# One folded weight matrix in place of two layers of a DLRM tower (float32, one core)

## The edit

The product of W (pairs by 256, `w_pairs_sb`) and the first 256 rows of W_top1 (`w1z_sb`) is formed once on the chip, as seven jobs in the last units of tile 0: two jobs turn the two halves of W (four transposes each), four jobs form one block of 124 rows of the product each (two matmuls of 128 rows by 512 columns), and one job carries the bias b through W_top1 (eight matmuls of one column). ACT copies each result out of `job_ps`. The result, `w_joined`, has four blocks of 124 rows; rows 124 to 127 of each block hold four of the 16 context rows of W_top1, and the same rows of `pij_t` (now two buffers) hold the context of the tile, loaded by SP. The stage that formed z, its two ACT (or ACT and DVE) additions, and the separate matmuls of the context are gone: a tile's first top layer is now 16 matmuls, where z and that layer were 8 and 12. The jobs of the tail have new places. At the end, the first three blocks are added to h1 ahead of the last sums, and four matmuls of the last block follow. The 96 loads of W, which stood behind all other loads, now stand six behind each chunk of the kernel's loads.

```diff
@@ -1,4 +1,5 @@
 from contextlib import ExitStack
+from itertools import islice
@@ -11,6 +12,9 @@
+CTX_BLOCK = CTX // BLOCKS
+assert BLOCK + CTX_BLOCK == 128
@@ -185,9 +189,13 @@
 NEXT_TILE_FROM = 28
-TAIL_PARTS = {5: (0, 0, 4), 9: (1, 0, 2), 10: (1, 2, 4), 11: (1, 4, 6), 12: (1, 6, 8), 16: (2, 0, 3), 17: (2, 3, 6),
-              18: (2, 6, 9), 19: (2, 9, 12), 23: (3, 0, 2), 24: (3, 2, 4), 25: (3, 4, 6), 26: (3, 6, 8), 31: (4, 0, 2)}
-TAIL_STEPS = (BLOCKS, D1 // 128 * BLOCKS, H1 // 128 * 3, H2 // 128 * 4, H2 // 128)
+TAIL_PARTS = {5: (0, 0, 4), 9: (1, 0, 3), 10: (1, 3, 6), 11: (1, 6, 9), 12: (1, 9, 12), 13: (1, 12, 16),
+              18: (2, 0, 2), 19: (2, 2, 4), 20: (2, 4, 6), 21: (2, 6, 8), 26: (3, 0, 2)}
+TAIL_STEPS = (BLOCKS, H1 // 128 * BLOCKS, H2 // 128 * 4, H2 // 128)
...
+JOIN_AT = {31: ("turn", 0), 32: ("turn", 1), 33: ("join", 0), 35: ("join", 1), 36: ("join", 2), 37: ("join", 3),
+           38: ("bias", 0)}
 JOB_LAG = 2
@@ -210,13 +218,15 @@
             found.append(("rows", of, group))
+    if tile == 0 and u in JOIN_AT:
+        found.append(JOIN_AT[u])
     if tile > 0 and u in TAIL_PARTS:
...
 def signals(job):
-    return job[0] == "rows" or job[4] == TAIL_STEPS[job[2]]
+    return job[0] != "tail" or job[4] == TAIL_STEPS[job[2]]
@@ -291,17 +301,17 @@
         pij = [sb(f"pij{h}", [ROWS, PAIRS]) for h in range(2)]
-        pij_t = sb("pij_t", [BLOCK, BLOCKS, ROWS])
-        z_t = sb("z_t", [128, D1 // 128, ROWS])
+        pij_t = [sb(f"pij_t{h}", [128, BLOCKS, ROWS]) for h in range(2)]
         h1_t = sb("h1_t", [128, H1 // 128, ROWS])
...
         b_pairs_sb = sb("b_pairs_sb", [128, D1 // 128])
-        ctx_sb = sb("ctx_sb", [CTX, ROWS + BATCH])
         w1z_sb = sb("w1z_sb", [128, D1 // 128, H1])
-        w1c_sb = sb("w1c_sb", [CTX, H1])
+        w_turned = sb("w_turned", [128, D1 // 128, PAIRS])
+        w_joined = sb("w_joined", [128, BLOCKS, H1])
+        b_joined = sb("b_joined", [128, H1 // 128])
         b1_sb = sb("b1_sb", [128, H1 // 128])
@@ -317,6 +327,8 @@
         w_pairs_loaded = sem("w_pairs_loaded")
+        w_ctx_loaded = sem("w_ctx_loaded")
+        ctx_loaded = [sem(f"ctx_loaded{t}") for t in range(TILES)]
         ident_ready = sem("ident_ready")
@@ -334,16 +346,15 @@
                    (w1z_sb[:, :, :], w1[0:D1, :].rearrange("(c p) o -> p c o", p=128)),
-                   (ctx_sb[:, :], ctx_t), (w1c_sb[:, :], w1[D1:D1 + CTX, :]), (b1_sb[:, :], b1),
+                   (b1_sb[:, :], b1),
                    (w2_sb[:, :, :], w2.rearrange("(c p) o -> p c o", p=128)),
...
         others = [b for b in range(T_BUFFERS) if b != free_first]
-        z_ps = [t_ps[free_first][:, o, 0:ROWS] for o in range(2)]
-        h1_ps = [t_ps[b][:, o, 0:ROWS] for b in others for o in range(2)]
-        h2_ps = [act_ps[:, 0:ROWS], job_ps[:, 0:ROWS]]
-        y_ps = t_ps[free_first][0:1, 0, 0:ROWS]
+        h1_ps = [t_ps[b][:, o, 0:ROWS] for b in (free_first, others[0]) for o in range(2)]
+        h2_ps = [t_ps[others[1]][:, o, 0:ROWS] for o in range(2)]
+        y_ps = job_ps[0:1, 0:ROWS]
@@ -364,17 +375,32 @@
             sp.dma_start(k_first[:, :], k_twice).then_inc(k_first_loaded, 16)
+            def load_ctx(tile):
+                for c in range(BLOCKS):
+                    sp.dma_start(pij_t[tile % 2][BLOCK:128, c, :],
+                                 ctx_t[c * CTX_BLOCK:(c + 1) * CTX_BLOCK, (tile + 1) * ROWS:(tile + 2) * ROWS])\
+                      .then_inc(ctx_loaded[tile], 16)
...
+            runs = iter(COLUMN_RUNS)
             for c, (a, b, group) in enumerate(CHUNKS):
...
                 sp.dma_start(k_sb[:, a:b], k_cols[:, a:b]).then_inc(k_loaded[c], 16)
+                for q, at, n in islice(runs, len(COLUMN_RUNS) // (len(CHUNKS) - 1)):
+                    sp.dma_start(w_pairs_sb[at % BLOCK:at % BLOCK + n, at // BLOCK, :], w_pairs[q:q + n, 0, :])\
+                      .then_inc(w_pairs_loaded, 16)
+            assert not list(runs)
             for to, of in WEIGHTS:
                 sp.dma_start(to, of).then_inc(weights_loaded, 16)
-            for q, at, n in COLUMN_RUNS:
-                sp.dma_start(w_pairs_sb[at % BLOCK:at % BLOCK + n, at // BLOCK, :], w_pairs[q:q + n, 0, :])\
-                  .then_inc(w_pairs_loaded, 16)
...
-            sp.wait_ge(last_act, 7)
+            for c in range(BLOCKS):
+                sp.dma_start(w_joined[BLOCK:128, c, :], w1[D1 + c * CTX_BLOCK:D1 + (c + 1) * CTX_BLOCK, :])\
+                  .then_inc(w_ctx_loaded, 16)
+            for tile in range(TILES):
+                if tile >= 2:
+                    sp.wait_ge(job_done, tail_job(tile - 2, 1) + 1)
+                load_ctx(tile)
...
+            sp.wait_ge(last_act, 6)
             sp.dma_start(y, y_row[:, :]).then_inc(y_stored, 16)
@@ -432,6 +458,32 @@
+            def turn(half):
...
+                pe.wait_ge(w_pairs_loaded, 16 * len(COLUMN_RUNS))
+                pe.wait_ge(job_done, job_number(("turn", half)))
+                for c in range(BLOCKS):
+                    done = pe.transpose(job_ps[:, c * BLOCK:(c + 1) * BLOCK],
+                                        w_pairs_sb[:, c, half * 128:(half + 1) * 128], ident[0:BLOCK, 0:BLOCK])
+                done.then_inc(job_in_psum, 1)
...
+            def join(c):
...
+                pe.wait_ge(weights_loaded, 16 * len(WEIGHTS))
+                pe.wait_ge(job_done, job_number(("join", c)))
+                for half in range(D1 // 128):
+                    done = pe.matmul(job_ps[0:BLOCK, :], w_turned[:, half, c * BLOCK:(c + 1) * BLOCK],
+                                     w1z_sb[:, half, :], start=half == 0, stop=half == 1)
+                done.then_inc(job_in_psum, 1)
...
+            def carry_bias():
+                pe.wait_ge(job_done, job_number(("bias", 0)))
+                for o in range(H1 // 128):
+                    for half in range(D1 // 128):
+                        done = pe.matmul(job_ps[:, o:o + 1], w1z_sb[:, half, o * 128:(o + 1) * 128],
+                                         b_pairs_sb[:, half:half + 1], start=half == 0, stop=half == 1)
+                done.then_inc(job_in_psum, 1)
@@ -445,29 +497,19 @@
                 if stage == 1:
-                    pe.wait_ge(w_pairs_loaded, 16 * len(COLUMN_RUNS))
+                    if first == 0:
+                        pe.wait_ge(ctx_loaded[tile], 16 * BLOCKS)
+                        pe.wait_ge(w_ctx_loaded, 16 * BLOCKS)
                     for o, c in (divmod(step, BLOCKS) for step in range(first, end)):
                         done = pe.matmul(job_ps[:, o * ROWS:(o + 1) * ROWS],
-                                         w_pairs_sb[:, c, o * 128:(o + 1) * 128], pij_t[:, c, :],
+                                         w_joined[:, c, o * 128:(o + 1) * 128], pij_t[tile % 2][:, c, :],
                                          start=c == 0, stop=c == BLOCKS - 1)
                 if stage == 2:
-                    pe.wait_ge(weights_loaded, 16 * len(WEIGHTS))
-                    for o, c in (divmod(step, 3) for step in range(first, end)):
-                        if c < 2:
-                            done = pe.matmul(job_ps[:, o * ROWS:(o + 1) * ROWS],
-                                             w1z_sb[:, c, o * 128:(o + 1) * 128], z_t[:, c, :],
-                                             start=c == 0, stop=False)
-                        else:
-                            done = pe.matmul(job_ps[:, o * ROWS:(o + 1) * ROWS],
-                                             w1c_sb[:, o * 128:(o + 1) * 128],
-                                             ctx_sb[:, (tile + 1) * ROWS:(tile + 2) * ROWS],
-                                             start=False, stop=True)
-                if stage == 3:
                     for o, c in (divmod(step, 4) for step in range(first, end)):
...
                                          start=c == 0, stop=c == 3)
-                if stage == 4:
+                if stage == 3:
                     for c in range(first, end):
@@ -480,6 +522,12 @@
                         transpose_rows(*job)
+                    elif kind == "turn":
+                        turn(*job)
+                    elif kind == "join":
+                        join(*job)
+                    elif kind == "bias":
+                        carry_bias()
                     else:
@@ -505,53 +553,47 @@
-            def add_z(c):
-                for o in range(D1 // 128):
-                    done = pe.matmul(z_ps[o], w_pairs_sb[:, c, o * 128:(o + 1) * 128],
-                                     pij_t[:, c, :], start=c == 0, stop=c == BLOCKS - 1)
-                return done
+            def add_h1(c, outs):
+                for o in outs:
+                    done = pe.matmul(h1_ps[o], w_joined[:, c, o * 128:(o + 1) * 128],
+                                     pij_t[(TILES - 1) % 2][:, c, :], start=c == 0, stop=c == BLOCKS - 1)
+                    if c == BLOCKS - 1:
+                        done.then_inc(last_mm, 1)
...
```

(81 more changed lines are left out.)

## The program it belongs to

```python
# e: [512, 32, 64], row b of field f is tbl_f[ids[b, f]]
rows, cols = np.triu_indices(32, k=1)              # 496 pairs
p, q = e[:, rows, :], e[:, cols, :]
pij = einsum('bpe,dpe,bpd->bp', p, kernel, q)      # [512, 496]
z = pij @ W.T + b                                  # W [256, 496], b [256]
h = concatenate([z, dense_ctx], axis=1)            # dense_ctx [512, 16]
h = maximum(h @ W_top1 + b_top1, 0)                # W_top1 [272, 512]
h = maximum(h @ W_top2 + b_top2, 0)                # W_top2 [512, 256]
y = h @ W_top3                                     # [512, 1]
```

## The kernel as it stood

| | us |
|---|---|
| median of 3 runs (lowest to highest) | 258.02 (257.75 to 258.44) |
| the profiled execution | 258.13 |
| its span in the trace | 256.3 |
| DVE busy | 210.8 (82%) |
| PE busy | 200.3 (78%) |
| ACT busy | 197.3 (77%) |
| POOL busy | 178.4 (70%) |

### Profiler output for the unedited kernel

How to read it: one execution, slowest core, us unless ns; L and a number is a source line. 1 busy time by engine, 2 the same in 40 slices (tenths; PEclk the granted TensorE clock), 3 DMA queues, 4 the chain that set the end, 5 groups by cost and what they waited for, 6 DMA issues and landing times.

```text
span 256.3 us, 4799 instructions
## 1 busy us (share of the span) xinstructions
PE 200.3 (78%) x952; PEld 100.0 (39%) x952; DVE 210.8 (82%) x252; ACT 197.3 (77%) x1746; POOL 178.4 (70%) x209
## 2 busy tenths in 40 slices
PE   0147596767865999988786999978758999999686
PEld 0024242222232455543333455433224545443465
DVE  0025979999999699999998978789999986999921
ACT  2007599999999869999989997987819688599511
POOL 5777777777777777777397788888850785699600
PEclk9999979999999799999999999979997999999858
DMA  4456789722211111111001110000000000000000
GB/s 102 128 169 210 254 289 354 197 44 45 44 44 36 29 28 27 26 28 27 10 3 26 27 23 15 17 18 17 15 15 0 3 4 0 1 3 1 0 0 3
DMA packets 9551, 14.61 MB, mean 57 GB/s; under 512 B 4129, under 2 KB 5265, under 8 KB 9522
## 3 DMA queue, kind: packets, MB, share of 16 engines
q1 hardware_dynamic: 5426, 10.10, 12.4%
q0 software_dynamic: 4096, 4.20, 8.1%
HBM read 14.28 MB, written 0.00 MB: 56 GB/s over the span
## 4 chain that ended last, share of the span: by engine, by line
POOL 42%; PE 30%; issue 16%; DVE 9%; DMA 2%; ACT 0%; DVEq 0%
POOL emb L394 34%; PE t_ps L496 18%; POOL product L406 8%; DVE product L584 5%; DVE pij L571 3%; PE job_ps L450 2%; PE job_ps L457 2%; PE job_ps L467 2%; PE t_ps L538 1%; PE job_ps L461 1%; DMA emb<-tbl,ids_sb 1%; DMA ids_sb<-ids 1%; PE job_ps L436 1%; PE act_ps L547 0%; PE job_ps L431 0%
## 5 line engine op out<-in xcount | busy, mean ns | idle before, releaser
L584 DVE TENSOR_TENSOR product<-t_ps,emb 128x1024 f32<-128x1024 f32 (+4 forms) x156 | 154.3, 1021 | 29.8 <-PE t_ps L500 16.1
L625 ACT ACTIVATE product<-product 128x64 f32<-128x64 f32 x776 | 166.9, 438 | 13.0 <-DVE product L584 13.0
L496 PE MATMUL t_ps<-k_sb,emb_t 64*128 64x512 f32 (+5 forms) x624 | 146.5, 573 | 23.8 <-DVE product L584 16.3
L625 ACT ACTIVATION_READ_ACCUMULATOR product<-product 128x1 f32 x776 | 159.6, 352 | 0.0
L394 POOL DMA_INDIRECT emb<-tbl,ids_sb x128 | 121.0, 946 | 38.9 <-issue 36.9
L496 PEld LDWEIGHTS t_ps<-k_sb,emb_t 64*128 64x128 f32 x624 | 56.0, 196 | 82.5 <-issue 68.1
L406 POOL TENSOR_TENSOR product<-product 128x512 f32<-128x512 f32 (+5 forms) x75 | 56.7, 762 | 23.7 <-DVE product L584 19.6
L571 DVE TENSOR_REDUCE pij<-product 128x16 f32<-128x1024 f32 (+5 forms) x88 | 67.1, 769 | 5.5 <-POOL product L406 5.5
L614 ACT COPY emb_t<-job_ps 128x512 f32<-128x512 f32 (+1 forms) x20 | 12.9, 644 | 25.7 <-PE job_ps L431 25.6
L431 PE MATMUL job_ps<-ident,emb 128*128 128x128 f32 x64 | 12.5, 311 | 23.8 <-DMA emb<-tbl,ids_sb 22.6
L628 ACT ACTIVATE product<-product 128x64 f32<-128x64 f32 x60 | 25.5, 431 | 3.1 <-DVE product L584 3.0
(11 more groups left out here) (42 smaller groups left out, 54.4 us busy)
## 6 DMA issues: line engine op xcount, KB each, us to landing
k_sb<-k_cols SPq DMA_DIRECT2D x4, 640.0 KB, 8.9
emb<-tbl,ids_sb POOLq DMA_INDIRECT x128, 2.4
k_sb<-k_cols SPq DMA_DIRECT2D x2, 576.0 KB, 4.2
k_sb<-k_cols SPq DMA_DIRECT2D x2, 554.5 KB, 4.5
k_sb<-k_cols SPq DMA_DIRECT2D x2, 469.5 KB, 5.3
k_sb<-k_cols SPq DMA_DIRECT2D x2, 448.0 KB, 4.0
k_sb<-k_cols SPq DMA_DIRECT2D x1, 555.0 KB, 6.2
w1z_sb<-w SPq DMA_DIRECT2D x1, 512.0 KB
```

Of the source, the lines that this page charges most:

```text
L496: done = pe.matmul(t_ps[g % T_BUFFERS][:, half, 0:width], rows[own, m, :], k_sb[own, at:at + width], start=True, stop=True)
L584: done = dve.tensor_tensor(product[g % PRODUCT_BUFFERS][:, 0:2 * width].rearrange("p (h x) -> p h x", h=2), t_ps[g % T_BUFFERS][:, :, 0:wi ...
L625: done = act.activation(terms, terms, ACT.Copy, accum_out=act_ps[:, at:at + 1])
```

## Measured

Change in run time: +2.9%.

The changed kernel took 264.44 us in the median of four runs (263.95 to 265.24), beside 257.88 us (256.40 to 258.44) for the kernel before. The ratio is 1.0287, with a 95% interval of 1.0246 to 1.0328: slower by 6.6 us. The profiled execution has a span of 262.0 us, where it was 256.3.

The account below looks back on a forecast made before the run. It saw a serial end without overlap, and DVE and ACT nearly full at the end of tile 0, where PE waits for gathered rows; 258.0 - 2.5 (end) - 1.0 (middle tiles) + 1.5 (tile 0) = 256.0 us, range 253.3 to 260.0.

Parts of the forecast that it names:

- rival: Tile 0: one bank serves seven jobs, ACT lags, PE waits, DVE starves; 6 us late, 260.5 us; chance of slower 0.22.
- tile 0's new work: Tile 0: about 7 us of PE for products, 2 to 3 more for transposes and bias; delay 1.5 us of the total.
- PE's gaps: Tile 0: PE's small gaps, with the wait for the gather, take most of the new work.
- a wait of 2.2 us for gathered rows: End of tile 0: PE waits 2.21 us for tile 1's last gathered rows, taken as room for the new work.
- ACT's lack of room: End of tile 0: ACT has only 0.9 of 26 us free, which leaves a delay put at 1.5 us.
- The end: Last tile's end: four matmuls, about 1.9 us, replace the work from 245.56 to 250.65 us; net 2.5 us less.
- the 0.7 us that the slow clock was to take back in layer 2: Last tile's end: layer 2 falls into the slow clock as well, giving back some 0.7 us.
- The middle tiles: Tiles 1 to 3: PE loses four matmuls and ACT two additions of z in each; 1.0 us less in all.
- The new order of loads: Interleaved loads of W, taken as free.

## Review

### Why the prediction was wrong

The kernel took 264.4 us; the prediction was 256.0, with 253.3 to 260.0 as its range and faster as the likelier side. One term of its sum was sized far too small, and the mechanism that made it large stood only in its rival.

**Main cause.** The slowdown is the fold itself, that is, the seven jobs that form W times W_top1 on the chip in the last units of tile 0. With these jobs left out, constants in place of their results, and everything else of the change kept, the kernel took 254.5 us, 3.1 us less than the kernel before in the same session, and 9.9 less than the changed kernel. The loss comes about in one stretch: from 60 us to the start of tile 1, DVE had the same 17.5 us of work, but took 28 us for it instead of 17.5.

**The step that failed: tile 0's new work, put at 1.5 us of the total, measured at 9.9.** The prediction summed PE's new work (9 to 10 us), took off PE's gaps and a wait of 2.2 us for gathered rows, and left the rest to a guess. Three things were wrong with it.

- PE's work was 12.5 us, not 9 to 10. A product of two matmuls with 512 columns took 1.95 to 1.98 us where PE ran at full clock, near the estimate (four times 0.23 us for each matmul), but the first such product took 3.42 us at the slower clock, and the bias, eight matmuls of one column with their weight loads, took 1.95 us. The Trainium skill, FP8 and Floating Point Precision, TensorE Precision Notes, counts four passes for true float32. The Trainium skill, TensorE: Matmul & The Clock Gate, Part 1, gives 215.7 ns from start to start for 512 columns at full clock. An estimate from the two pages is 0.86 us for one float32 matmul; here one took 0.95 us.
- The room for it was smaller. In the 17.5 us before tile 1 the kernel before had 4.5 us of PE free, and the gather wait held 2.2 us more, so that 5.8 of the 12.5 us found no room. When PE did all of the fold's work and nothing waited for it or copied it, the kernel took 258.0 us, some 3.5 more than without the fold; tile 1 started 7.7 us late, and part of that was made up later. A loss of this kind could have been worked out from the profile of the kernel before.
- The sum had no term for jobs that alternate between two engines; it took ACT's lack of room into the same guess of 1.5 us. All seven use one PSUM bank. PE can't start one before ACT has copied the last, ACT can't reach that copy before a unit's sums (3.3 us for the 16 pairs of one unit), and ACT, once there, stands still until PE is done, while its own sums fall behind. This part is the larger one. With all seven jobs, their copies and their waits kept, but four transposes (0.6 to 1.1 us) as PE's work in each, the kernel took 261.2 us, 6.7 more than without the fold, though PE's work was down to 5.0 us.

The parts, 3.5 and 6.7 us, come to 10.2, near the 9.9 us of the whole. They are not strictly separate, since the second kernel has two fifths of the PE work too.

**What the second part is not.** It is not the width of ACT's copies: with six copies of 16 columns instead of about 500 the kernel took 264.4 us, unchanged, and tile 1 started at 88.2 us, also unchanged. It is only in small part the place of the copies behind one unit's sums, and the slow clock that followed the wait for one: with the copies a unit earlier PE had the full clock from 60 to 86 us, and tile 1 came 2.3 us earlier, but still 8.5 us later than without the fold; the total was 264.1 us, no change that is clear of the noise. What remains is the exchange itself, waits on both sides, and the sums that ACT didn't do meanwhile. With short PE work DVE waited 5.2 us for PE and 4.2 us for ACT's sums between 58 and 98 us; in the changed kernel it waited 12.4 us for PE and 0.8 for ACT's sums. How the 6.7 us of the total divide among these was not measured.

**The clock.** In the changed kernel PE waited 1.77 us for ACT ahead of the second turning job, and the product that followed took 3.42 us, where the later ones took 1.95 to 1.98. With short PE work a wait of 1.85 us was followed by 4 us at a granted clock of 0.50, the lower of the two levels, 1.2 GHz. The Trainium skill, TensorE: Matmul & The Clock Gate, Part 1, says that with one or two busy cores on a die the clock has only two states, half rate and full, and that it is PE's activity that releases the full one. The traces agree as far as their lowest and highest windows go, 0.50 and 1.00. But not every such wait was followed by the slow clock: at 92.04 us the changed kernel waited 2.01 us, and the two units behind it took 1.45 us, as at full clock; with the narrow copies the same wait of 2.01 us was followed by 2.72 us for the same two units. The prediction used the clock for the end, and did not think of it where the new waits would arise.

**The rival came true in kind.** It said that one bank serves all jobs, ACT lags, PE waits and DVE starves, with tile 0 late by 6 us. It was 10.6 us, of which 9.3 were left at the last product. The rival's own time, 260.5 us, lay outside the stated range, which ended at 260.0. It deserved more than a chance of 0.22: the profile before had DVE with no idle time at all and ACT with 0.3 us in the 17.5 us up to tile 1, and PE took part in every hand-over.

**The end, put at 2.5 us less, was 3.6.** From the last unit's product to the end of the span it was 15.0 us before and 11.4 after; without the fold it was 11.6. The replacement of z and the second half of layer 1 by four matmuls was right. From the last block to layer 2 it was 3.4 us less (5.1 to 1.7 us), and the 0.7 us that the slow clock was to take back in layer 2 did not come in the changed kernel: its matmuls took 2.5 us, and 2.6 before. Without the fold they took 3.6 us, but there the matmuls ahead of them took 1.2 us in place of 2.1, so the give-back depends on where in the end the clock falls. With the narrow copies it did not fall there at all (granted clock 0.99), and the end took 10.1 us.

**The middle tiles, put at 1.0 us less, gave nothing that shows.** From the start of tile 2 to the last product it was 107.7 us before, and 107.0 to 108.4 us in the seven kernels that have the new stages. The 0.7 us or so that this stretch should have given is smaller than that scatter, so it is neither shown nor excluded. A likely reason, not tested, is that DVE had been busy 37.2 of 38 us in such a stretch, so that nobody waited for the four matmuls that PE lost.

**The new order of loads, taken as free,** was not told apart from nothing: with W's loads put last again the kernel without the fold took 253.1 us beside 254.5, with overlapping intervals.

### What to carry to other kernels

Work that is done once is not free in a pipeline whose engines are all near full: hold it against the free time of the engine in that very stretch, not over the whole run, and give the hand-overs through a single buffer a term of their own. Here seven of them, with 5.0 us of PE work, cost 6.7 us, about 1 us each, where the piece of ACT's work that a copy had to wait for took 3.3 us. Ask who is starved meanwhile; here it was DVE, which had nothing to spare and waited for PE or for ACT's sums. A fold of weights like this one gains at the serial end (3.6 us here), and to keep that it needs either a stretch where PE and ACT idle or more than one buffer, neither of which was tried here.

### What the runs showed of the hardware

A short wait of PE can be followed by the slow clock, and then costs more than itself. Without the fold, PE waited 2.06 us for gathered rows at 84 us, and PE's next two units took 2.73 us; with W's loads last, PE came later, waited 1.11 us for the same rows, and the same two units took 1.67 us. The granted clock is in the windows of the two kernels, first without the fold:

```profile
84.00:88.00 4.00, 4.00 (x16) 2.21 (x16) 1.30 (x2) 3.60 (x33) 3.09 (x4) 0.62 0.16 27
```

Then with the loads of W last too:

```profile
84.00:88.00 4.00, 3.95 (x22) 2.10 (x22) 3.67 (x5) 4.00 (x39) 3.09 (x4) 1.00 0.13 27
```

It was 0.62 in the mean of these 4 us in the first, and 1.00 in the second. Tile 1 had begun 1.3 us later in the second (78.63 beside 77.35), and tile 2 began 1.3 us earlier (132.35 beside 133.67). This is one trace of each.

The length of the last wait does not settle it. In the changed kernel a wait of 1.12 us at 56 us was followed by 4 us at a mean granted clock of 0.57, while its wait of 2.01 us at 92 us was followed by the full clock: the next two units took 1.45 us. In the kernel with narrow copies on ACT the same wait was followed by the slow clock:

```profile
92.14 1.08 PE L490 MATMUL job_ps<-ident,pij 128*124 128x128 f32 x4 [2.01 <-ACT pij L682]
93.15 2.72 PE L546 MATMUL t_ps<-k_sb,emb_t 64*128 64x384 f32 x8
```

What tells these cases apart, the runs do not show.
